# A GRU with an int8 layer behind it: the second pair's input products spread over the loading of the first weights, and a narrower warm-up tile

## The diff under test

Pair 1's products for r and z (`second_gi`, 8 groups of three) no longer follow the last piece: one group goes with the eighth piece (two there), and one with each of the four later pieces, and two come behind the transpose of the first state. Pair 1's input is loaded after the fifth piece of the weights and not after the tenth, and its high part is made after the sixth piece's. Two more products of the tile of ones follow the fifth piece. That tile has 128 columns and is read four times over, where it had 512. GpSimd's three subtractions of weights wait for the sum of the biases too.

```diff
@@ -51,9 +51,10 @@
         bias_rows = sb("bias_rows", [P, 2, 3 * HALF])
         bias_rzn, bias_hh = bias_rows[:, 0], bias_rows[:, 1]
         bias_hn = bias_hh[:, RZ:]
-        warm = sb("warm", [P, 4 * P], BF16)
+        warm = sb("warm", [P, P], BF16)
         wscale_row = sb("wscale_row", [P, D])
         fbias_row = sb("fbias_row", [P, D])
+        warm_wide = warm[:].rearrange("p (a n) -> p a n", a=1).broadcast_to([P, 4, P])
         ident = sb("ident", [P, P])
         ones = sb("ones", [P, P])
 
@@ -285,7 +286,7 @@
                 sp.dma_start(wih[:, i, k], W_ih[i, k]).then_inc(wih_loaded[piece], 16)
                 if piece == 3:
                     load_x0(1)
-                if piece == 9:
+                if piece == 4:
                     load_x(1, 1)
             sp.wait_ge(wih_loaded[7], 16)
             sp.dma_start(h[:, 0], h0[:]).then_inc(h0_loaded, 16)
@@ -362,6 +363,7 @@
 
             split_x_lo(1, 1)
             pool.wait_ge(wih_lo_ready, len(PIECES))
+            pool.wait_ge(biases_ready, 1)
             make_t(T3)
             make_t(T1)
             pool.wait_ge(t_ready, 2)
@@ -484,7 +486,7 @@
                     act.activation(x_hi[:, 0, part], x_raw[:, 0, part], ACT.Copy).then_inc(x0_hi_ready, 1)
                 act.wait_ge(wih_loaded[piece], 16)
                 act.activation(wih_hi[:, k, i * RZ:(i + 1) * RZ], wih[:, i, k], ACT.Copy).then_inc(wih_hi_ready, 1)
-                if piece == 9:
+                if piece == 5:
                     split_x_hi(1, 1)
             def split_t_hi(i, count):
 
@@ -946,7 +948,7 @@
             def keep_clock(n):
 
                 for _ in range(n):
-                    pe.matmul(ps_gi[0][:], warm[:, 0:P], warm[:], start=True, stop=True)
+                    pe.matmul(ps_gi[0][:], warm[:], warm_wide, start=True, stop=True)
 
             def transpose_tail_q(i, bank_):
 
@@ -1166,9 +1168,24 @@
                 if k == K - 1 and part == 2:
                     last.then_inc(gi_done[i], 1)
 
+            def second_gi(n):
+
+                k, i = n // 2, n % 2
+                if n == 0:
+                    pe.wait_ge(x_lo_ready, 1)
+                for part, (xs, ws) in enumerate(PARTS):
+                    last = pe.matmul((ps_ffn, ps_gi_d)[i][:], xs[:, 1, k], ws[:, k, i * RZ:(i + 1) * RZ],
+                                     start=(k == 0 and part == 0), stop=(k == K - 1 and part == 2))
+                if k == K - 1:
+                    last.then_inc(gi_done[i], 1)
+
+            def keep_warm(n):
+
+                for _ in range(n):
+                    pe.matmul(ps_ffn[:], warm[:], warm_wide, start=True, stop=True)
+
             pe.wait_ge(warm_ready, 1)
-            for _ in range(WARM):
-                pe.matmul(ps_ffn[:], warm[:, 0:P], warm[:], start=True, stop=True)
+            keep_warm(WARM)
             for piece in range(len(PIECES)):
                 pe.wait_ge(wih_hi_ready, piece + 1)
                 if piece == 6:
@@ -1177,19 +1194,22 @@
                 if piece in (0, 6):
                     pe.wait_ge(x0_lo_ready, piece // 6 + 1)
                 first_gi(piece, 1)
-                if piece == 0:
-                    for _ in range(3):
-                        pe.matmul(ps_ffn[:], warm[:, 0:P], warm[:], start=True, stop=True)
+                if piece in (0, 4):
+                    keep_warm(3 if piece == 0 else 2)
                 if piece > 0:
                     pe.wait_ge(wih_lo_ready, piece)
                     first_gi(piece - 1, 2)
+                if piece == 7:
+                    second_gi(0)
+                if piece >= 7:
+                    second_gi(piece - 6)
             pe.wait_ge(wih_lo_ready, len(PIECES))
             first_gi(len(PIECES) - 1, 2)
             pe.wait_ge(ident_ready, 1)
             pe.wait_ge(h0_loaded, 16)
             transpose_h(0, 0)
-            gi_matmuls(1, 1, 0, range(K))
-            gi_matmuls(1, 1, 1, range(K))
+            second_gi(6)
+            second_gi(7)
 
             def body(trip):
                 for s in range(BODY):
```

## What the kernel has to compute

```python
def cell(h, x):
    gi = x @ W_ih + b_ih
    gh = h @ W_hh + b_hh
    i_r, i_z, i_n = jnp.split(gi, 3, axis=-1)
    h_r, h_z, h_n = jnp.split(gh, 3, axis=-1)
    r = jax.nn.sigmoid(i_r + h_r)
    z = jax.nn.sigmoid(i_z + h_z)
    n = jnp.tanh(i_n + r * h_n)
    h_new = (1.0 - z) * n + z * h
    return (h_new, h_new)
...
q, in_scale = per_token_quant_int8(x)
acc = jnp.einsum('bsk,nk->bsn', q, weight, preferred_element_type=jnp.int32)
out = acc.astype(jnp.float32) * in_scale * w_scale[:, 0] + bias
return out.astype(jnp.float16)
```

## Baseline

| | before |
|---|---|
| time, median of 3 | 659.78 us (659.14 to 659.82) |
| the profiled execution | 659.44 us, span 657.7 us |
| TensorE matmuls busy | 651.2 us (99%) |
| VectorE busy | 508.1 us (77%) |
| ScalarE busy | 151.4 us (23%) |
| GpSimd busy | 301.0 us (46%) |
| chain that ended last | 97% TensorE, 1% DMA, 1% SyncE's queue, 1% VectorE |

### Profiler output for the unedited kernel

How to read it: one execution, slowest core, us unless ns; L and a number is a source line. 1 busy time by engine, 2 the same in 40 slices (tenths; PEclk the granted TensorE clock), 3 DMA queues, 4 the chain that set the end, 5 groups by cost and what they waited for, 6 DMA issues and landing times.

```text
span 657.7 us, 10651 instructions
## 1 busy us (share of the span) xinstructions
PE 651.2 (99%) x3463; PEld 366.1 (56%) x3463; DVE 508.1 (77%) x1106; ACT 151.4 (23%) x338; POOL 301.0 (46%) x365
## 2 busy tenths in 40 slices
PE   8999999999999999999999999999999999999997
PEld 5555565555655555555555655655555655655543
DVE  6879778778777878778777777887778787786776
ACT  6522113121221312112121221312213121121111
POOL 1872444463543644444553543644435544532224
PEclk9999999999999999999999999999999999999999
DMA  9520111110111102111021111102111020121111
GB/s 325 226 65 0 33 33 49 34 49 31 48 32 48 48 16 64 32 32 48 25 55 32 41 38 48 48 16 64 32 32 48 16 64 32 32 65 33 33 32 49
DMA packets 18960, 33.64 MB, mean 51 GB/s; under 512 B 3072, under 2 KB 4224, under 8 KB 18944
## 3 DMA queue, kind: packets, MB, share of 16 engines
q1 hardware_dynamic: 18784, 33.24, 17.4%
q10 hardware_dynamic: 160, 0.20, 0.1%
HBM read 25.03 MB, written 8.39 MB: 51 GB/s over the span
## 4 chain that ended last, share of the span: by engine, by line
PE 97%; DMA 1%; SPq 1%; DVE 1%; issue 0%; ACT 0%; DVEq 0%
PE ps_rz L918 35%; PE ps_gi_rz L1021 21%; PE ps_n L925 17%; PE ps_gi_n L1021 9%; PE ps_ffn L942 4%; PE ps_gi_d L1021 3%; PE ps_hT L898 2%; PE ps_gi_rz L890 2%; PE ps_hT L934 1%; DMA wih<-W_ih 1%; PE ps_gi_n L890 1%; SPq L285 1%; PE ps_gi_rz L949 1%; PE ps_ffn L890 0%; PE ps_gi_d L890 0%; DVE wih_lo L567 0%
## 5 line engine op out<-in xcount | busy, mean ns | idle before, releaser
L918 PE MATMUL ps_rz<-whh_rz,hT 128*64 128x512 f32 x1024 | 233.8, 598 | 0.0
L425 POOL TENSOR_TENSOR zh<-rz,h 128x256 f32<-128x256 f32 x64 | 46.8, 731 | 312.1 <-ACT rz L517 312.1
L918 PEld LDWEIGHTS ps_rz<-whh_rz,hT 128*64 128x64 f32 x1024 | 67.8, 136 | 133.1 <-issue 110.0
L925 PE MATMUL ps_n<-whh_n,hT 128*64 128x256 f32 x1024 | 121.4, 379 | 0.0
L925 PEld LDWEIGHTS ps_n<-whh_n,hT 128*64 128x64 f32 x1024 | 73.5, 137 | 64.3 <-issue 36.6
L517 ACT ACTIVATE rz<-ps_rz 128x512 f32<-128x512 f32 x64 | 38.2, 597 | 248.8 <-DVE ps_rz L815 248.8
L815 DVE TENSOR_TENSOR ps_rz<-ps_rz,gi 128x512 f32<-128x512 f32 x64 | 44.8, 699 | 46.1 <-PE ps_rz L918 45.9
L477 ACT ACTIVATE hT<-ps_hT 128x256 f32<-128x256 f32 x64 | 24.5, 384 | 121.8 <-PE ps_hT L898 121.8
L1021 PE MATMUL ps_gi_rz<-wih_hi,x_hi 128*128 128x512 f32 x112 | 49.9, 446 | 0.0
L523 ACT ACTIVATE ps_n<-ps_n 128x256 f32<-128x256 f32 x64 | 23.6, 368 | 112.4 <-DVE ps_n L837 112.4
L356 POOL TENSOR_TENSOR x_lo<-x_raw,x_hi 128x512 fp32r<-128x512 f32 x31 | 40.0, 1290 | 11.3 <-ACT x_hi L466 11.3
(11 more groups left out here) (174 smaller groups left out, 1093.7 us busy)
## 6 DMA issues: line engine op xcount, KB each, us to landing
x_raw<-x_cols SPq DMA_DIRECT2D x31, 256.0 KB, 2.6
x_tok<-x SPq DMA_DIRECT2D x62, 128.0 KB, 2.6
out<-y_tok SPq DMA_DIRECT2D x61, 128.0 KB, 2.3
wih<-W_ih SPq DMA_DIRECT2D x12, 256.0 KB, 4.6
whh_rz<-W_hh_rz SPq DMA_DIRECT2D x4, 512.0 KB, 7.6
whh_n<-W_hh_n SPq DMA_DIRECT2D x2, 512.0 KB, 9.4
bias_rows<-biases SPq DMA_DIRECT2D x1, 768.0 KB, 5.6
x_raw<-x_cols SPq DMA_DIRECT2D x2, 128.0 KB, 3.2
```

Source lines behind the costliest of these rows:

```text
L425: pool.tensor_tensor(zh[:], rz[:, HALF:RZ], h[:, s % 2], ALU.mult).then_inc(zh_ready, 1)
L918: last = pe.matmul(ps_rz[half * B:(half + 1) * B, :], hT[:, slot, 2 * j + kh], whh_rz[:, i, half * RZ:(half + 1) * RZ], start=(i == 0), st ...
L925: last = pe.matmul(ps_n[half * B:(half + 1) * B, 0:HALF], hT[:, slot, 2 * j + kh], whh_n[:, i, half * HALF:(half + 1) * HALF], start=(i == ...
```

## Forecast, written ahead of the run

It took TensorE's unbroken chain from step 0's start as the bound: at most 0.8 us of holes filled, 0.5 us given back to warm-ups and late pieces, 0.3 us left, giving 659.4 us, between 658.5 and 660.1.

## Timing with the edit

The kernel needs nearly the same time, 0.15% more.

The changed kernel is slightly slower: 660.83 us against 659.63 (medians of 21 runs each), a recorded ratio of 1.0015 with a 95% interval of 1.0009 to 1.0021 (the quotient of the medians is 1.0018). Its runs also lie further apart: 659.23 to 662.18 us, where those of before lie between 659.06 and 660.44. The profiled execution took 660.10 us.

A forecast was written before the change was run, and what follows sets the result against it.

The forecast's parts named there:

- only the first 21 us matter: Before step 0: the change acts only there; afterwards the chain of waits is TensorE's own work, which the diff leaves alone.
- the time moves as step 0's start moves: Whole kernel: the time shifts by what the start of step 0's products on TensorE, at 21.36 us, shifts.
- 0.8 us of holes at the last pieces: TensorE before step 0: about 0.5 and 0.3 us idle waiting for the last pieces, filled by pair 1's products; 0.8 at most.
- 0.5 us of it would be given back: TensorE before step 0: the warm-ups and the wait for late pieces together cost 0.5 us of the gain.
- The term for the pieces: Pair 1's input transferred and converted ahead of later weight pieces on ScalarE: those pieces become ready some 0.6 us later.
- The 0.3 us left: Start of step 0: net gain expected after 0.5 us of the 0.8 us at most is given back.
- the warm-ups would cost up to 0.5 us: TensorE: two new warm-up products take 0.5 us where they delay real work, partly sitting in the wait for pieces.
- VectorE's later sums would be absorbed: VectorE takes pair 0's sums later, expected to be covered by the 3.65 us of step 0's first products.

## Afterwards

### Why the prediction was wrong

**The main cause.** The change makes two paths to the second time step (step 1) longer, and the later of them sets the time. In two profiles of the changed kernel step 1 begins at 30.98 and 31.02 us, where it began at 30.60. In the first, TensorE was late: pair 1's input, transferred and converted ahead of pieces of the input weights, let the seventh piece start at 11.24 us and not at 10.11, with 10.5 us of nearly unbroken products behind it. In the second, GpSimd was late: its new wait for the sum of the biases let its subtractions start at 18.16 us and not at 15.24, and VectorE sat idle 0.72 us until GpSimd had the factor 1 - z of the first state. GpSimd's lateness cost another 0.1 us at step 3 in both. What is lost there stays to the end: the last step began 0.55 and 0.62 us late. Both parts have to be undone to see a gain. With the input moved back behind the seventh piece alone, step 0 began 0.58 us earlier than before (20.78) and step 1 no earlier (30.61). With GpSimd's wait taken out alone, step 1 began at 30.89 and the kernel took 659.85 us. With both, step 1 began at 29.92 and the kernel took 659.37 us, beside 660.10 us of the change on the same chip.

**That only the first 21 us matter, and the time moves as step 0's start moves: this step failed.** It took TensorE's chain for the only one. In the second profile of the change, step 0 began at 21.34 us, where it had begun at 21.36, and the next step was 0.42 us late all the same. The prediction left the added wait on GpSimd out of its sum, at nothing and without a reason. That GpSimd's path was close behind could have been read off: GpSimd was idle 1.30 us ahead of step 0's factors, 1 - z was ready 0.95 us before VectorE used it (27.64 and 28.59), and the wait ties a chain of some 11.4 us (16.78 to 28.23 in the first profile) to the landing of the biases.

**That 0.8 us of holes at the last pieces could be won: right as a bound.** With the input moved back behind the seventh piece, step 0 began 0.58 us earlier than before, and 0.69 with GpSimd's wait taken out too.

**That 0.5 us of it would be given back: mis-sized, and this step failed too.** The late pieces and warm-ups were to cost 0.5 us of 0.8. In the first profile the holes of 0.8 us were closed and step 0 still began 0.38 us later, so about 1.2 us were given back; in the second 0.8. The term for the pieces was 0.6 us; the seventh piece came 1.13 and 0.74 us later. In the first profile the pieces were late twice, once on the queue (ScalarE waited 0.68 us for the sixth) and once on ScalarE, where pair 1's input (0.62 us) goes ahead of the seventh. The old order with the early input alone began step 0 at 21.38, and its products left no holes at the last pieces: that input has already moved the holes to the front, and nothing is left for the new order to fill. (The 0.3 us left also give 659.5 us from 659.78, and not the 659.4 of the forecast.)

**That the warm-ups would cost up to 0.5 us: not seen.** With them starting at 9.46 us in the first profile, the next piece began at 10.20, behind the conversion that ran from 9.51 to 10.14; they lay in a wait for it. No run leaves them out. The narrow tile cost nothing that is seen either: with the wide tile the kernel took 660.05 us.

**That VectorE's later sums would be absorbed: the outcome holds, but by luck.** The sums came no later: they began at 18.04 us, where they had begun at 18.22, since the sum of the biases ahead of them took 0.69 us in place of 2.42 with GpSimd waiting for it. VectorE was idle 1.41 us ahead of step 0's sum. With GpSimd's wait taken out the sums did come later (18.57), and VectorE was still idle 0.79 us there, as against 0.84 before. So the wait eased VectorE where it had time to spare, and held up GpSimd where it soon had none.

**What stays open.** The two profiled executions (660.10 and 660.16 us) were 0.66 and 0.72 us longer than that of before, most of which is the last step's 0.55 and 0.62. But the median was 1.20 us above the kernel before in 21 runs and 0.51 in 11 others, on another occasion. Both profiled executions lie below the median of the 21 runs; eight of the 32 runs were above 661 us, and none of them was profiled. That later landings of the pieces and the biases lengthen both paths there is argued, not shown. The comparison of the paths also rests on one profile of each variant. Nor do the intervals tell the changed kernel's single variants from each other; only with both parts undone is the median clear of the change's on the same chip (0.73 us, about 0.2 to 1.2 by resampling the runs).

### What to carry to other kernels

A transfer put ahead in a queue delayed what stood behind it here, and also what is issued only after a later one has landed: the biases, issued when the eighth weight piece was in (10.19 us before, 11.21 and 11.04 after). Follow each wait that a change adds, on an engine that looks idle too, to the first operand on the main path that it delays, and compare the slack (here 1.30 us of idle time on GpSimd and 0.95 us up to VectorE's use) with the delay. Look for the operand in the next steps too: here the lateness that step 0 absorbed came out at step 3. Where two paths end nearly together, undo both before judging either.

### What was not expected of the hardware

The same sum of the biases on VectorE took 2.42 us in the kernel before, where it ran beside GpSimd's subtraction of weights (begun 0.53 us ahead of it), and 0.69 us in the changed kernel, where GpSimd waited for it. With that wait alone taken out of the changed kernel it took 1.97 us, having begun 0.98 us behind the subtraction:

```profile
16.57 1.97 DVE L571 TENSOR_TENSOR bias_rows<-bias_rows 128x512 f32<-128x512 f32 x1 [1.06 <-DMA bias_rows<-biases]
```

In all four profiles without the wait the sum ended 2.94 to 2.95 us after GpSimd's first subtraction had begun, whether it started 0.53 or 1.03 us behind it: the later it came, the less it was held up. The Trainium skill, in "SBUF — State Buffer", section "SBUF: two separate sides", says that VectorE with two operands from SBUF and a GpSimd instruction that reads SBUF share a pair of ports as an exclusive lock, and that the later one fully blocks; these times agree.

The biases' landing also varies between executions of one program: their transfer took 5.5 and 6.3 us from issue to landing in the two profiles of the changed kernel.
